# Cross-attention on 8 cores: the x and Wq input regrouped from four transfers into three, with 13 noisy warm-up matmuls instead of 16

**Trace summary.** The page is one execution under the profiler, slowest core; times in us unless marked ns, Lnnn a source line. Parts: engine busy times, 40 slices in busy tenths (PEclk is TensorE's granted clock), DMA queues, the critical chain, the costliest instruction groups (busy, mean ns, idle before and its releaser), DMA issues.

```text
span 53.4 us, 763 instructions; the slowest of 8 cores (52.4 to 53.4 us)
## 1 busy us (share of the span) xinstructions
PE 49.4 (93%) x272; PEld 42.8 (80%) x272; DVE 36.3 (68%) x59; ACT 28.1 (53%) x51; POOL 17.6 (33%) x18
## 2 busy tenths in 40 slices
PE   4999799988999999999999999999999999999910
PEld 3799488847878888888889988889999999888900
DVE  0300769109998989803999999999920769996830
ACT  4500514077829996007899995925918597400000
POOL 4000000000000000547999384183999079100000
PEclk9999999999999999999999999999999999999999
DMA  0389896999999898999200000000000000002764
GB/s 0 71 313 273 193 279 193 272 320 377 307 328 288 328 301 146 126 317 377 113 0 0 0 0 0 6 0 0 0 0 12 0 0 0 0 0 107 285 243 150
DMA packets 2579, 7.65 MB, mean 143 GB/s; under 512 B 400, under 2 KB 656, under 8 KB 2448
## 3 DMA queue, kind: packets, MB, share of 16 engines
q1 hardware_dynamic: 2576, 7.61, 48.0%
HBM read 6.56 MB, written 1.05 MB: 142 GB/s over the span
## 4 chain that ended last, share of the span: by engine, by line
PE 73%; DMA 18%; ACT 2%; SPq 1%; DVE 1%; issue 1%; DVEq 0%
PE bank L461 19%; DMA xq_raw<-in_xT_Wq_dram 18%; PE bank L470 7%; PE bank L405 7%; PE bank L404 7%; PE bank L406 7%; PE bank L448 5%; PE bank L447 5%; PE bank L444 5%; PE bank L472 4%; PE bank L426 2%; ACT xq_hi L191 2%; PE bank L432 2%; PE bank L429 2%; PE bank L480 2%; SPq L135 1%
## 5 line engine op out<-in xcount | busy, mean ns | idle before, releaser
L282 DVE TENSOR_TENSOR xq_lo<-xq_raw,xq_hi 128x512 fp32r<-128x512 f32 (+2 forms) x14 | 11.6, 859 | 2.7 <-ACT xq_hi L191 2.5
L191 ACT CAST xq_hi<-xq_raw 128x512 fp32r<-128x512 f32 (+2 forms) x14 | 8.1, 619 | 7.9 <-DMA xq_raw<-in_xT_Wq_dram 7.9
L157 POOL TENSOR_TENSOR xq_raw<-xq_raw,ck_raw 128x512 f32<-128x512 f32 x1 | 1.3, 1287 | 20.5 <-DVE xq_raw L317 20.5
L470 PE MATMUL bank<-k_both,q_hi 128*128 128x512 f32 x16 | 5.7, 399 | 0.0
L282 DVE TENSOR_TENSOR ck_lo<-ck_raw,ck_hi 128x1024 fp32r<-128x1024 f32 x4 | 4.8, 1224 | 0.4 <-ACT ck_hi L191 0.4
L191 ACT CAST ck_hi<-ck_raw 128x1024 fp32r<-128x1024 f32 x4 | 4.1, 1050 | 1.2 <-DMA ck_raw<-in_cT_Wk_dram 1.2
L448 PE MATMUL bank<-ck_hi,ck_lo 128*128 128x512 f32 x12 | 4.7, 390 | 0.0
L447 PE MATMUL bank<-ck_lo,ck_hi 128*128 128x512 f32 x12 | 4.7, 390 | 0.0
L472 PE MATMUL bank<-k_both,q_lo 128*128 128x256 f32 x16 | 4.5, 281 | 0.0
L163 POOL TENSOR_TENSOR x_bv<-x_rows,bv_rows 128x512 f32<-128x512 f32 x3 | 4.3, 1438 | 0.0
L426 PE MATMUL bank<-xq_hi 128*128 128x512 f32 x12 | 3.4, 408 | 0.7 <-DVE xq_hi L296 0.4
(11 more groups left out here) (90 smaller groups left out, 132.5 us busy)
## 6 DMA issues: line engine op xcount, KB each, us to landing
xq_raw<-in_xT_Wq_dram SPq DMA_DIRECT2D x4, 512.0 KB, 8.0
ck_raw<-in_cT_Wk_dram SPq DMA_DIRECT2D x4, 512.0 KB, 11.9
wv_raw<-in_Wv_dram SPq DMA_DIRECT2D x1, 1024.0 KB, 18.0
x_rows<-in_x_dram SPq DMA_DIRECT2D x1, 1024.0 KB, 19.7
out_dram<-out_rows SPq DMA_DIRECT2D x3, 256.0 KB, 2.1
bv_rows<-in_bv_dram SPq DMA_DIRECT2D x1, 256.0 KB, 17.7
out_dram<-out_rows SPq DMA_DIRECT2D x2, 128.0 KB, 2.0
bqk_col<-in_bqk_dram SPq DMA_DIRECT2D x1, 4.0 KB, 9.8
```

What stands on the lines that cost most here:

```text
L191: nc.scalar.copy(hi, raw).then_inc(done, 1)
L282: nc.vector.tensor_tensor(lo, raw, hi.bitcast(F32), ALU.subtract).then_inc(done, 1)
L470: nc.tensor.matmul(s_bank[k][:, :], q_hi[:, c, cols(k)], k_both[:, :, c, keys], start=c == 0, stop=False, skip_group_check=True)
```

**Old kernel.**

| | before |
|---|---|
| time, median of 3 runs | 54.92 us (54.6 to 55.35) |
| the profiled execution: time, span | 55.0 us, 53.4 us (cores 52.4 to 53.4 us) |
| TensorE matmul busy | 49.4 us (93%) |
| VectorE, ScalarE, GpSimd busy | 36.3, 28.1, 17.6 us |
| chain that ended last | TensorE 73%, DMA 18% |
| DMA | 7.65 MB, mean 143 GB/s |

**Computes.**

```python
Q = jnp.einsum('bqd,de->bqe', x, Wq) + bq          # x, ctx: (16, 256, 512) float32, Wq, Wk, Wv: (512, 512)
K = jnp.einsum('bkd,de->bke', ctx_1024, Wk) + bk
V = jnp.einsum('bkd,de->bke', ctx_1024, Wv) + bv
scores = jnp.einsum('bqe,bke->bqk', Q, K)
attn = jax.nn.softmax(scores, axis=-1)
out = jnp.einsum('bqk,bke->bqe', attn, V) + x
```

**Modification.** The 512 rows of `xT_Wq` are dealt out otherwise. Before, chunk c of partition p held row 128c + p. After, partition p holds rows 4p to 4p+3 in its chunks 0 to 3; weights and tokens of a row stay together, so the sum over all rows is the same. The four transfers become three: 640 of the 1,024 columns of chunk 0 (320 KB: tokens and one block of Wq); the rest of chunk 0 with chunk 1 (704 KB); chunks 2 and 3 (1 MB). Each is one contiguous piece per partition. TensorE does the three products of the first bank on chunk 0 ahead of the other three banks, VectorE's cast of the second Wq block of chunk 0 moves behind the first subtraction, and the noisy warm-ups go from 16 to 13.

```diff
--- before.py
+++ after.py
@@ -13,7 +13,7 @@
 P = 128
 NCORES = 8
 PLAIN_WARMUPS = 6
-NOISY_WARMUPS = 16
+NOISY_WARMUPS = 13
 
 
 def xattn_program(nc, x, xT_Wq, cT_Wk, Wv, bqk, bv, out):
@@ -33,6 +33,7 @@
 
         def sems(name, n):
             return [sem(f"{name}{k}") for k in range(n)]
+
 
 
         MIDDLE = P + COLS
@@ -103,7 +104,7 @@
         first_hi_at = [(1, 1), (3, 3), (5, 4), (6, 4)]
         rest_hi_at = [(2, 2), (4, 4), (5, 4), (6, 4)]
 
-        xq_loaded, ck_loaded, wv_loaded = sems("xq_loaded", DC), sems("ck_loaded", DC), sem("wv_loaded")
+        xq_loaded, ck_loaded, wv_loaded = sems("xq_loaded", DC - 1), sems("ck_loaded", DC), sem("wv_loaded")
         bqk_loaded, bv_loaded, rows_loaded = sem("bqk_loaded"), sem("bv_loaded"), sem("rows_loaded")
         out_stored = sem("out_stored")
 
@@ -131,8 +132,12 @@
         out_pieces = [(2, 0, D, bank[6]), (3, 0, D, bank[7]), (0, 0, D, bank[4]), (1, 0, H, bank[5]), (1, H, D, last_bank)]
 
         def sync_program(sp):
-            for c in range(DC):
-                sp.dma_start(xq_raw[:, c, :], xT_Wq[c]).then_inc(xq_loaded[c], 16)
+            groups = xT_Wq.rearrange("c p w -> (c p) w").rearrange("(p t) w -> p (t w)", t=DC)
+            all_xq = xq_raw[:, :, :].rearrange("p c w -> p (c w)")
+            W = COLS + D
+            sp.dma_start(all_xq[:, 0:MIDDLE], groups[:, 0:MIDDLE]).then_inc(xq_loaded[0], 16)
+            sp.dma_start(all_xq[:, MIDDLE:2 * W], groups[:, MIDDLE:2 * W]).then_inc(xq_loaded[1], 16)
+            sp.dma_start(all_xq[:, 2 * W:], groups[:, 2 * W:]).then_inc(xq_loaded[2], 16)
             sp.dma_start(bqk_col[:, :, :], bqk).then_inc(bqk_loaded, 16)
             for c in range(DC):
                 sp.dma_start(ck_raw[:, c, :], cT_Wk[c]).then_inc(ck_loaded[c], 16)
@@ -194,7 +199,7 @@
                 nc.scalar.activation(hi, raw, ACT.Identity, bias=bqk_col[:, which, k:k + 1]).then_inc(done, 1)
 
             for c, first, last in xq_act:
-                act.wait_ge(xq_loaded[c], 16)
+                act.wait_ge(xq_loaded[1 if c == 0 and first == SECOND else min(c, 2)], 16)
                 hi_of(xq_hi[:, c, first:last], xq_raw[:, c, first:last], xq_hi_done)
 
             def ck_hi_of(c):
@@ -292,11 +297,15 @@
             for c in range(DC):
                 if c < 2:
                     dve.wait_ge(xq_loaded[c], 16)
-                    for first, last in ((QUARTER, MIDDLE), (MIDDLE, SECOND)):
-                        nc.vector.tensor_copy(xq_hi[:, c, first:last], xq_raw[:, c, first:last]).then_inc(xq_hi_dve_done, 1)
+                    nc.vector.tensor_copy(xq_hi[:, c, QUARTER:MIDDLE], xq_raw[:, c, QUARTER:MIDDLE]).then_inc(xq_hi_dve_done, 1)
+                if c == 1:
+                    nc.vector.tensor_copy(xq_hi[:, 1, MIDDLE:SECOND], xq_raw[:, 1, MIDDLE:SECOND]).then_inc(xq_hi_dve_done, 1)
                 dve.wait_ge(xq_hi_done, first_hi_at[c][0])
                 dve.wait_ge(xq_hi_dve_done, first_hi_at[c][1])
                 lo_of(xq_lo[:, c, 0:MIDDLE], xq_raw[:, c, 0:MIDDLE], xq_hi[:, c, 0:MIDDLE], xq_lo_done)
+                if c == 0:
+                    dve.wait_ge(xq_loaded[1], 16)
+                    nc.vector.tensor_copy(xq_hi[:, 0, MIDDLE:SECOND], xq_raw[:, 0, MIDDLE:SECOND]).then_inc(xq_hi_dve_done, 1)
                 dve.wait_ge(xq_hi_done, rest_hi_at[c][0])
                 dve.wait_ge(xq_hi_dve_done, rest_hi_at[c][1])
                 lo_of(xq_lo[:, c, MIDDLE:], xq_raw[:, c, MIDDLE:], xq_hi[:, c, MIDDLE:], xq_lo_done)
@@ -414,8 +423,16 @@
             for _ in range(NOISY_WARMUPS):
                 nc.tensor.matmul(bank[7][:, 0:L], noise[:, 0, 0:P], noise[:, 1, :], start=True, stop=True)
 
+
+            pe.wait_ge(xq_hi_done, first_hi_at[0][0])
+            pe.wait_ge(xq_hi_dve_done, first_hi_at[0][1])
+            nc.tensor.matmul(q_bank[0][:, :], xq_hi[:, 0, weights(0)], xq_hi[:, 0, tokens], start=True, stop=False)
+            pe.wait_ge(xq_lo_done, 1)
+            nc.tensor.matmul(q_bank[0][:, :], xq_hi[:, 0, weights(0)], xq_lo[:, 0, tokens], start=False, stop=False)
+            nc.tensor.matmul(q_bank[0][:, :], xq_lo[:, 0, weights(0)], xq_hi[:, 0, tokens], start=False, stop=False)
+
             for c in range(DC - 1):
-                tiles = range(DC)
+                tiles = range(1 if c == 0 else 0, DC)
                 pe.wait_ge(xq_hi_done, first_hi_at[c][0])
                 pe.wait_ge(xq_hi_dve_done, first_hi_at[c][1])
                 for k in tiles:
```

**Forecast.** It took arrival of the xq transfers to set when TensorE may begin each first-projection chunk. Chunk 2's delay of +1.3 or +0.9 us, less 0.5 to 0.6, made about +0.4: 55.3 us, range 54.1 to 56.3.

**After the run.** New time over old: 1.0859, so slower.

| | before | after |
|---|---|---|
| time, median of 6 runs | 54.83 us (54.60 to 56.48) | 59.63 us (59.13 to 59.78) |
| ratio | | 1.0859, 95% interval 1.0781 to 1.0937 |
| the profiled execution: time, span | 55.0 us, 53.4 us | 59.78 us, 58.1 us |
| TensorE matmul busy | 49.4 us (93%) | 51.4 us (88%) |
| cores, shortest to longest span | 52.4 to 53.4 us | 53.4 to 58.1 us |

The account below looks back on a forecast made before the run.

Parts of the forecast that it names:

- arrival sets the path: First projection: the chain opens with 9.40 us of xq transfers, then a 1.05 us cast; any TensorE delay carries to the end.
- the smaller first transfer lands 0.7 to 0.9 us earlier: Start of chunk 0: 320 KB instead of 512 KB lands 0.7 to 0.9 us earlier, but feeds only three matmuls, 0.7 us.
- the nine remaining products of chunk 0 would have to wait for the first megabyte: Rest of chunk 0: needs the second transfer, landing at 7.85 us, plus a cast, so the nine begin near 8.2 us.
- the products after it go on at one every 0.227 us: Rest of chunks 0 and 1: 21 matmuls at 0.227 us each from 8.2, ending at 13.0 us instead of 11.84.
- larger pieces would raise the rate and give back 0.5 us: xq transfers: packets up to 8 KB instead of 4 KB and fewer transfers may raise the rate, some 0.5 us off.
- chunk 2 would be held back by the one transfer of 1 MB for chunks 2 and 3: Slowest core: chunk 2 waits for the full 2 MB, 12.42 + 1.05 = 13.45 us instead of 12.16.
- 13 warm-ups end 0.7 us earlier: Before the first products: 13 warm-ups instead of 16 end near 5.04 us instead of 5.75.
- early cores would be late by about 0.9 us: Cores like core 0: chunk 2 ready only at 11.8 us, later by 1.5, of which about 0.9 reaches TensorE.
- all this adds up to +0.4 us: Whole kernel: +1.3 or +0.9, less 0.5 to 0.6, taken as about +0.4 us.
- The slowest core's +1.3: Start of chunk 2 on the slowest core: a loss of 1.3 us if the transfer rate stays.

**Why the prediction was wrong.**

The main cause of the 8.6%: after the change TensorE gets three products' worth of data and then nothing until a second, 704 KB transfer lands, and after the idle stretch of up to 3.4 us it runs at half its clock for the work that follows. (A chunk is one of the four 512 KB quarters of x and Wq, 12 matmuls of work; chunks 0 and 1 make the first megabyte.) On the slowest core, a start of chunk 2 at 17.00 instead of 12.16 us, 4.84 later, is 2.07 us of waiting and 2.77 us of halved clock (21 matmuls that took 7.54 us instead of 4.77). Ten filler matmuls on no input data put into the gap, with transfers and waits untouched, brought the ratio from 1.086 to 1.036. On two cores whose second transfer landed at the same time (9.35 us without, 9.32 us with fillers), chunk 2 began at 16.74 and at 14.53 us, and the spans were 57.9 and 55.6 us. The whole change but for the dealing of the rows (row 128c + p in chunk c of partition p, as before) still gave 1.074 (1.068 to 1.080).

Point by point:

- That arrival sets the path and that a delay of TensorE reaches the end: right. The 4.84 us at chunk 2 appear as 4.7 us in the span.
- That the smaller first transfer lands 0.7 to 0.9 us earlier: right. Its median over the cores was 4.22 us, against 4.89 for chunk 0 before. It gained nothing, as three products do not last until the next transfer.
- That the nine remaining products of chunk 0 would have to wait for the first megabyte: right, and it is where the loss begins. The prediction had TensorE stop near 5.7 us and resume near 8.2, so an idle stretch of about 2.5 us was in its own numbers.
- That the products after it go on at one every 0.227 us: this is the step that failed, and the largest. They came every 0.427 us on the slowest core until 15.1 us. No term for the clock was in the sum, and the profile before gave no hint of one: its clock was 0.995 to 1.000, and a wait of 1.03 us on its core 1 had left the pace whole. The Trainium skill says in TensorE: Matmul & The Clock Gate, section "HAM oscillation — how this bites in real kernels", that waits for DMA between short groups of matmuls make TensorE fall back and start the next group at half rate. This trace agrees: granted 0.50 from 9 to 15 us, after an idle stretch of 3.27 us.
- That larger pieces would raise the rate and give back 0.5 us: wrong in sign. In the five profiles with rows dealt 4p to 4p+3 the first megabyte had landed at a median of 8.1 to 8.7 us, in the three with the old dealing at 7.1 to 7.5. On the slowest core it landed at 9.08, where 7.85 was assumed; these 1.23 us are the part of the 2.07 us of waiting that was not foreseen. The other 0.84 was, as chunk 1 was forecast to end at 13.0, past the 12.16 at which chunk 2 began before. All four chunks had landed at a median of 11.88 us after and 11.09 before. With the grouping and the 16 warm-ups of before and only the rows dealt anew, the first megabyte still came at a median of 8.11, so the dealing is what goes with the delay; the mechanism in the memory was not tried.
- That chunk 2 would be held back by the one transfer of 1 MB for chunks 2 and 3 (13.45 us): not so. It landed at 12.92, its cast could end at 13.97, and the products of chunk 1 would have ended at 14.23 even at full clock. The second transfer was the tight one. For an early core, too, it was: core 0 had chunk 1 at 7.34 us before, and 7.34 + 0.35 + 21 x 0.227 is 12.5, later than the 11.8 at which the prediction had chunk 2 ready.
- That 13 warm-ups end 0.7 us earlier and thereby help: in the kernel before, 13 alone cost 2.4% (1.9 to 3.0). Of four cores whose chunk 0 came at 5.5 to 5.8 us, all idled and two then did much of it at half pace (on one of them, after 0.93 us of idling, it took 4.65 us, against 2.84 on a core that kept its pace), while two with early data ended at 51.5 and 51.8 us, below the 52.4 of the quickest core in the profile before. In the kernel after it hardly counts: 16 instead of 13 gave 1.084 against 1.086.
- That early cores would be late by about 0.9 us: near only where the clock held, and by luck. The two cores that kept it needed 53.4 and 53.8 us, against 52.5 for both before. But the prediction had them wait for chunk 2; on the quicker of them its cast could end at 11.95 us and its products began at 12.33, as TensorE was still at work on chunk 1. The time is that of the slowest of eight, and six had lost their clock.
- That all this adds up to +0.4 us: the sum does not follow from its terms. The slowest core's +1.3 less 0.5 is +0.8, and the slowest core sets the time; +0.4 is the early core's share. Even +0.8 is far from what was measured.

What is shown and what is not: the split into wait and clock is read from one core's trace, and the filler run confirms that shortening the idle stretch removes more than half of the loss. The early products of the first bank were not tried by themselves, without the new grouping. The price of the new dealing in time is open, since with it alone four runs spread from 55.05 to 58.44 us. That arrivals were later is seen in the medians of all five profiles with it, one execution each; the ranges over the cores overlap.

**What to carry to other kernels.**

When a change lets the matrix engine start early on a small first piece, reckon how long that piece keeps it busy and when the next one lands; the idle stretch between costs once as waiting and may cost again as half pace afterwards, here 2.07 and 2.77 us. Either cut the next transfer so that work follows work, or put filler matmuls into the gap and not only ahead of it. Both helped here, with five transfers 57.01 us and with fillers 57.38 instead of 59.63, and neither reached the 54.8 of the kernel before. Count matmuls per microsecond, not busy share, and look at every core, since a few late cores set the time.

**What the hardware showed that was not expected.**

- The length of the gap alone did not decide the pace. In one execution of the kernel before with 13 warm-ups, a gap of 0.93 us was followed by half pace on core 4 and those of 1.24 and 1.72 us by full pace on cores 2 and 0.
- The record of the granted clock and the pace can differ. That core 4 ran at half pace (8 matmuls in 3.55 us, one every 0.444) with a record of 1.00; its longest matmul there took 768 ns, as the longest did in the kernel after where the record was 0.50 (767 ns). The pace is the surer sign. In the same page of the Trainium skill, TensorE: Matmul & The Clock Gate, section "Seeing it yourself", the recorded clock events are called unreliable on trn2; the trace of that kernel agrees.
- The same amount of data landed later when partition p held rows 4p to 4p+3, so that the pieces of a transfer for neighbouring partitions start 16 KB apart in memory and not 4 KB: the first megabyte by 0.6 us in the median with four transfers (8.11 against 7.50) and by 0.9 with the new grouping (8.42 against 7.52).
